# Last attention of an eight-stage block: earlier fold, scores begun among the query products, three weight buffers, transposes one round late

### Which function is being tuned?

```python
def _L3_xattn_ref(q, k, v, Wq, bq, Wk, bk, Wv, bv, interference, amp, Wo, bo):
    def proj(x, W, bias):
        y = x @ W.T + bias
        y = y.reshape(b, s, H, dk, M)
        return jnp.transpose(y, (0, 2, 1, 3, 4))
    qh, kh, vh = (proj(q, Wq, bq), proj(k, Wk, bk), proj(v, Wv, bv))
    def interfere(x):
        return x + 0.1 * amp[0] * jnp.einsum('bhsdi,hij->bhsdj', x, interference)
    qh, kh, vh = (interfere(qh), interfere(kh), interfere(vh))
    scores = jnp.einsum('bhqdm,bhkdm->bhqkm', qh, kh) / math.sqrt(dk)
    weights = jax.nn.softmax(scores, axis=3)
    out = jnp.einsum('bhqkm,bhkdm->bhqdm', weights, vh)
    out = jnp.transpose(out, (0, 2, 1, 3, 4)).reshape(b, s, dm)
    return out @ Wo.T + bo
...
x = x + _L2_ffn_ref(_layernorm(x, axis=-1), ...)
x = x + _L3_xattn_ref(_layernorm(x, axis=-1), ctx_4096, ctx_4096, ...)
x = x + _L3_ffn_ref(_layernorm(x, axis=-1), ...)
```

### What was edited?

The mixing matrices are built in `ffn2`, and the fold waits for the last read of the dense sums there instead of the end of the stage. The first key products stand ahead of the transposes of x; the queries are made two by two, with the first scores behind the first two. The weights get three buffers for a time that rotate through free places. A round's transposes and value product are issued one round later than before. The next stage's first weights are loaded in two parts, behind the last value tiles, which are now made at round 14 and no more at round 12.

```diff
 def ffn2(m):
     def sync(sp):
...
+        sp.dma_start(f(ASG, D).bitcast(I32), dram["assign"]).then_inc(asg_in.sem, 16)
+        m.load(sp, SM3, dram["small3"], m.sm3_in)
         m.load(sp, W3, dram["attn3"], m.w3_in)
         m.load(sp, WO3, dram["wo3"], m.wo3_in)
-        m.load(sp, SM3, dram["small3"], m.sm3_in)
-        sp.dma_start(f(ASG, D).bitcast(I32), dram["assign"]).then_inc(asg_in.sem, 16)
     def vector(v):
...
+        v.wait_ge(*m.sm3_in(16))
+        m.own(v, v.tensor_scalar(f(SI, 16), f(SM3 + 12, 16), 0.1, f(SM3 + 28, 1), ALU.mult, ALU.mult))
+        for T in range(DC):
+            mix = f(MIX + T * P, P)
...
+            s = v.tensor_scalar(f(BVB + T * P, P), f(ONES, P), f(SM3 + 8 + T, 1), None, ALU.mult)
+        s.then_inc(m.mix_done.sem, 1)
-    m.end = x_done(NT)
+    m.end, m.y_read = x_done(NT), y_done(NT)

 def attn3(m):
+    PR = [R + 2048, R + 6144, R + 4096] + [(XT, R + 6144, XT + 2048)[j % 3] for j in range(3, NU)]
     def sync(sp):
...
         sp.wait_ge(*vx_done(2 * DC))
-        m.load(sp, W1, dram["w1"], m.w1_in)
+        m.load(sp, W1, dram["w1"][:, 0:3 * INTER], m.w1_in)
+        sp.wait_ge(*turn_mm(4 * 13 + 4))
+        m.load(sp, W1 + 3 * INTER, dram["w1"][:, 3 * INTER:], m.w1_last)
     def tensor(pe):
-        pe.wait_ge(*start)
-        pe.wait_ge(*mix_done(1))
+        pe.wait_ge(*m.y_read)
+        pe.wait_ge(*m.mix_done(1))
...
+        for h in range(2):
+            pe.wait_ge(*vn_out(h + 1))
+            k_rows(0, h, h, range(DC))
         for t in range(NT):
+            b = 2 + t % 6
...
+            turn4(m, pe, b, f(XN + t * D, D)).then_inc(m.turned.sem, 1)
         pe.wait_ge(*m.xt_done(32 + NT))
-        for i in range(DC * 2):
...
-            s.then_inc(q_mm.sem, 1)
-        k_rows(0, 0, range(DC))
-        k_rows(0, 1, range(DC))
+        q_rows(0)
+        q_rows(1)
         score(0)
+        for i in range(2, 4):
+            q_rows(i)
         score(1)
+        for i in range(4, 6):
+            q_rows(i)
         for j in range(NU):
             if j + 2 < NU:
                 score(j + 2)
-            for h in range(4):
-                turn(j, h)
+            if j:
+                for h in range(4):
+                    turn(j - 1, h)
+            else:
+                q_rows(6)
+                q_rows(7)
             if T + 1 < DC:
...
                 k_rows(T + 1, u // 2, 7, range(2 * (u % 2), 2 * (u % 2) + 2))
-            times_v(j)
+            if j:
+                times_v(j - 1)
+        for h in range(4):
+            turn(NU - 1, h)
+        times_v(NU - 1)
     def vector(v):
         def top(j):
...
-            if j >= 2:
-                v.wait_ge(*turn_mm(4 * (j - 1)))
+            if j >= 3:
+                v.wait_ge(*turn_mm(4 * (j - 2)))
+            if j == 3:
+                v.wait_ge(*q_mm(8))
     def scalar(act):
+        act.wait_ge(*mask_bias(1))
+        keys(0, 0, 0)
+        keys(0, 1, 1)
...
+        for i in range(6):
+            queries(i)
+        exps(0)
         for j in range(NU):
+            if j == 0:
+                queries(6)
+                queries(7)
             if j + 1 < NU:
                 exps(j + 1)
-            if j:
-                keep(j - 1)
-            if u == 0:
-                values(T, 1)
-            for h in range(4):
...
-                act.activation(f(PT + h * 512, 512), bank[:, 4 + h % 2, :], ACT.Copy).then_inc(turn_out.sem, 1)
+            if j >= 2:
+                keep(j - 2)
+            if u == 0:
+                values(T, 0)
+            if u == 2:
+                values(T, 1)
+            if j:
+                turned(j - 1)
+            if T + 1 < DC and u % 2:
+                keys(T + 1, u // 2)
```

More of the change, by code:

```diff
@@ L1554 @@
 C1S, C1H = W0, W0 + 384
+MIX, SI, BVB = R + 11296, R + 8736, R + 6144
 def ffn2(m):
@@ L1571, in ffn2 @@
     start = m.end
-    m.ONES = ONES
+    m.mix_done = m.sem("attn3_mix")
     def sync(sp):
@@ L1622, in vector @@
         v.tensor_scalar(f(AHOT, D), f(ASG, D), m.const("posid")[:, 0:1], None, ALU.is_equal).then_inc(ahot_done.sem, 1)
+        v.wait_ge(*m.sm3_in(16))
+        m.own(v, v.tensor_scalar(f(SI, 16), f(SM3 + 12, 16), 0.1, f(SM3 + 28, 1), ALU.mult, ALU.mult))
+        for T in range(DC):
+            mix = f(MIX + T * P, P)
+            m.own(v, v.tensor_tensor(mix.rearrange("p (a b) -> p a b", b=M3),
+                                     m.const("block4").rearrange("p (a b) -> p a b", b=M3),
+                                     f(SI + 4 * T, M3).unsqueeze(1).broadcast_to([P, P // M3, M3]), ALU.mult))
+            v.tensor_tensor(mix, mix, m.const("ident"), ALU.add)
+            s = v.tensor_scalar(f(BVB + T * P, P), f(ONES, P), f(SM3 + 8 + T, 1), None, ALU.mult)
+        s.then_inc(m.mix_done.sem, 1)
         dt, top8 = f(DT, 512, NT, NCL), f(QSEL, NT)
@@ L1676, in attn3 @@
     f, A, bank, dram = m.f, m.A, m.bank, m.dram
-    MIX, SI, BQK, BKM, BVB, BVS = R + 11296, R + 8736, R + 8760, R + 8768, R + 6144, R + 6656
+    BQK, BKM, BVS = R + 8760, R + 8768, R + 6656
     FW = {"k": R + 24576, "q": R + 26624, "v": R + 28672}
     KX, QT, VN, OT, XN = R + 12288, R + 16384, C, R + 20480, R + 20480
-    VX, PT, PR, VD, W1 = R + 26624, R + 8832, XT, R, R
+    VX, PT, VD, W1 = R + 26624, R + 8832, R, R
     UN = 4
     NU = DC * UN
+    PR = [R + 2048, R + 6144, R + 4096] + [(XT, R + 6144, XT + 2048)[j % 3] for j in range(3, NU)]
     scale3 = 8 ** -0.5
-    m.w1_in, vd_in = m.sem("ffn3_w1_in"), m.sem("attn3_vd_in")
-    mix_done, fold_mm, fold_out, bias_mm, bias_out, mask_bias = (
-        m.sem(f"attn3_{n}") for n in ("mix", "fold_mm", "fold_out", "bias_mm", "bias_out", "mask_bias"))
+    m.w1_in, m.w1_last, vd_in = m.sem("ffn3_w1_in"), m.sem("ffn3_w1_last"), m.sem("attn3_vd_in")
+    fold_mm, fold_out, bias_mm, bias_out, mask_bias = (
+        m.sem(f"attn3_{n}") for n in ("fold_mm", "fold_out", "bias_mm", "bias_out", "mask_bias"))
     vn_mm, vn_out, q_mm, q_out, k_mm, k_out, bo_done = (
@@ L1743, in tensor, with k_rows, q_rows @@
             s.then_inc(vn_mm.sem, 1)
[L1744 to L1748, removed]
-        for i in range(DC * 2):
-            T, h = i // 2, i % 2
-            for c in range(DC):
-                s = mm(pe, bank[:, i, :], f(FW["q"] + c * D + T * P, P), f(XT + c * N + h * HALF, HALF), c, DC)
-            s.then_inc(q_mm.sem, 1)
[L1755 to L1762, removed]
+        def k_rows(T, h, b, chunks):
             for c in chunks:
-                s = mm(pe, bank[:, 7, :], f(FW["k"] + c * D + T * P, P), f(CT + c * N + h * HALF, HALF), c, DC)
+                s = mm(pe, bank[:, b, :], f(FW["k"] + c * D + T * P, P), f(CT + c * N + h * HALF, HALF), c, DC)
             if chunks[-1] == DC - 1:
                 s.then_inc(k_mm.sem, 1)
+        def q_rows(i):
+            T, h = i // 2, i % 2
+            if i >= 4:
+                pe.wait_ge(*q_out(i - 3))
+            for c in range(DC):
+                s = mm(pe, bank[:, 4 + i % 4, :], f(FW["q"] + c * D + T * P, P), f(XT + c * N + h * HALF, HALF), c, DC)
+            s.then_inc(q_mm.sem, 1)
+        for h in range(2):
+            pe.wait_ge(*vn_out(h + 1))
+            k_rows(0, h, h, range(DC))
+        for t in range(NT):
+            b = 2 + t % 6
+            if t < 6:
+                pe.wait_ge(*vn_out(b + 1))
+            else:
+                pe.wait_ge(*m.xt_done(32 + t - 5))
+            pe.wait_ge(*m.xn_done(40 + t + 1))
+            turn4(m, pe, b, f(XN + t * D, D)).then_inc(m.turned.sem, 1)
+        pe.wait_ge(*m.xt_done(32 + NT))
         def score(j):
@@ L1770, in score @@
             pe.wait_ge(*k_out(2 * T + u // 2 + 1))
+            pe.wait_ge(*q_out(2 * T + u // 2 + 1))
             if j:
@@ L1773, in score @@
             else:
-                pe.wait_ge(*q_out(8))
+                pe.wait_ge(*k_out(2))
             for p in range(2):
@@ L1787, in turn @@
                 pe.wait_ge(*turn_out(4 * j + h - 1))
+            else:
+                pe.wait_ge(*q_out(5 + h))
             for x in range(4):
-                s = pe.transpose(bank[:, 4 + h % 2, x * P:(x + 1) * P], f(PR + j % 2 * 2048 + (h * 4 + x) * P, P),
+                s = pe.transpose(bank[:, 4 + h % 2, x * P:(x + 1) * P], f(PR[j] + (h * 4 + x) * P, P),
                                  m.const("ident"))
@@ L1798, in times_v @@
                 pe.wait_ge(*ot_done(j))
+            else:
+                pe.wait_ge(*q_out(7))
             for p in range(2):
@@ L1815, in tensor @@
                 score(j + 2)
-            for h in range(4):
-                turn(j, h)
-            if T + 1 < DC:
-                k_rows(T + 1, u // 2, range(2 * (u % 2), 2 * (u % 2) + 2))
-            times_v(j)
-    def vector(v):
[L1823 to L1832, removed]
+            if j:
+                for h in range(4):
+                    turn(j - 1, h)
+            else:
+                q_rows(6)
+                q_rows(7)
+            if T + 1 < DC:
+                if u % 2 == 0:
```

(66 more changed lines are left out.)

### What does the profiler show before the change?

One profiled execution on the slowest core, in us unless ns is written; L12 is line 12 of the kernel. 1 busy time (PEld: TensorE's weight loads), 2 busy tenths in 40 slices (PEclk: granted clock), 3 DMA queues, 4 the chain that ended last, 5 costly groups with the idle time before them and its releaser, 6 DMA issues.

```text
span 1876.2 us, 21082 instructions
## 1 busy us (share of the span) xinstructions
PE 1643.7 (88%) x8794; PEld 1177.4 (63%) x8794; DVE 1023.8 (55%) x1327; ACT 504.7 (27%) x743; POOL 579.2 (31%) x370
## 2 busy tenths in 40 slices
PE   8879989997899599999989999997879576688998
PEld 2254368884588277777777777776454344447887
DVE  6987652234534545546455454555440566466666
ACT  4220020005312132323233232331012565540010
POOL 4827622113443123313133131320120233372121
PEclk9979899998999788999999999998889788799999
DMA  2000041002000210101101011002001111210000
GB/s 114 1 1 1 0 158 50 19 1 118 12 1 1 91 55 23 57 1 57 34 23 34 23 57 34 1 1 100 38 1 22 24 24 24 108 65 6 12 12 17
DMA packets 17872, 66.47 MB, mean 35 GB/s; under 512 B 1425, under 2 KB 9745, under 8 KB 13169
## 3 DMA queue, kind: packets, MB, share of 16 engines
q1 hardware_dynamic: 17776, 65.12, 10.0%
HBM read 58.82 MB, written 2.10 MB: 32 GB/s over the span
## 4 chain that ended last, share of the span: by engine, by line
PE 65%; DVE 18%; POOL 8%; issue 4%; ACT 3%; DMA 1%; SPq 0%; DVEq 0%; ACTq 0%; POOLq 0%
PE banks L270 40%; PE banks L264 19%; POOL arena L1521 3%; DVE arena L1365 2%; POOL arena L1955 2%; PE banks L1789 2%; DVE arena L1857 2%; PE banks L392 2%; DVE arena L435 1%; DVE arena L234 1%; POOL w_lo L2231 1%; POOL arena L1526 1%; POOL grouped_split L1540 1%; ACT arena L1455 1%; ACT arena L1454 1%
## 5 line engine op out<-in xcount | busy, mean ns | idle before, releaser
L270 PE MATMUL banks<-grouped_split 128*128 128x512 f32 x1536 | 390.6, 408 | 11.7 <-DVE grouped_split L1393 8.4
L270 PEld LDWEIGHTS banks<-grouped_split 128*128 128x128 f32 x1536 | 291.7, 195 | 79.2 <-DVE grouped_split L1393 9.4
L1521 POOL TENSOR_TENSOR arena<-arena,grouped 128x512 f32<-128x512 f32 x80 | 105.0, 1317 | 402.0 <-ACT arena L1455 402.0
L270 PE MATMUL banks<-experts_split 128*128 128x512 f32 (+1 forms) x792 | 180.0, 389 | 1.9 <-DVE experts_split L620 1.9
L270 PEld LDWEIGHTS banks<-experts_split 128*128 128x128 f32 (+1 forms) x792 | 146.1, 185 | 35.1 <-DVE experts_split L617 2.1
L1361 DVE TENSOR_TENSOR arena<-banks,grouped 128x512 f32<-128x512 f32 x80 | 54.6, 683 | 169.7 <-ACT arena L1455 169.7
L1365 DVE TENSOR_TENSOR arena<-arena 128x512 f32<-128x512 f32 x80 | 88.4, 1105 | 64.5 <-POOL arena L1521 63.7
L264 PE MATMUL banks<-dense 128*32 128x64 f32 (+4 forms) x1738 | 88.5, 307 | 38.6 <-ACT dense L1892 10.9
L264 PEld LDWEIGHTS banks<-arena 128*128 128x128 f32 x624 | 94.4, 215 | 28.5 <-issue 19.1
L264 PE MATMUL banks<-arena 128*128 128x64 f32 (+1 forms) x624 | 104.1, 319 | 8.5 <-DMA arena<-in_c 6.5
L648 DVE SCALAR_TENSOR_TENSOR arena<-banks,experts,arena 128x512 f32<-128x512 f32 x64 | 47.8, 750 | 111.3 <-PE banks L270 111.3
(11 more groups left out here) (276 smaller groups left out, 3008.4 us busy)
## 6 DMA issues: line engine op xcount, KB each, us to landing
grouped<-in_attn SPq DMA_DIRECT2D x16, 1024.0 KB, 5.0
experts<-in_expert SPq DMA_DIRECT2D x8, 1024.0 KB, 4.9
dense<-in_w SPq DMA_DIRECT2D x2, 3584.0 KB, 11.9
linear<-in_ffn SPq DMA_DIRECT2D x1, 4096.0 KB, 15.0
grouped<-in_attn SPq DMA_DIRECT2D x8, 512.0 KB, 3.6
dense<-arena SPq DMA_DIRECT2D x16, 256.0 KB, 4.5
dense<-in_attn SPq DMA_DIRECT2D x1, 3072.0 KB, 12.5
arena<-in_c SPq DMA_DIRECT2D x2, 1024.0 KB, 6.2
```

Of the source, the lines that this page charges most:

```text
L270: s = pe.matmul(dst, lhsT=lhsT[i], rhs=rhs[j], start=(k == 0 and x == 0), stop=(k == n - 1 and x == 2))
L1521: g_.tensor_tensor(rot, rot, f(SIN + h * HALF, HALF), ALU.mult).then_inc(rot_sin.sem, 1)
```

### How long did it take before?

| | |
|---|---|
| median of 3 runs | 1878.28 us (1871.68 to 1878.3) |
| the profiled execution's own time | 1877.51 us |
| its span | 1876.2 us |
| mean granted clock of TensorE | 0.933 |
| PE busy | 1643.7 us (88%) |
| DVE busy | 1023.8 us (55%) |
| ACT busy | 504.7 us (27%) |
| POOL busy | 579.2 us (31%) |

### Faster or slower?

Change in run time: -2.6%.

| | before | after |
|---|---|---|
| median | 1878.29 us (1871.68 to 1884.78, 4 runs) | 1831.18 us (1826.96 to 1831.94, 4 runs) |
| span of the profiled execution | 1876.2 us | 1830.6 us |
| granted clock, mean of the span | 0.933 | 0.942 |

The ratio is 0.9742, with a 95% interval of 0.9713 to 0.977: the kernel became 47 us faster, where 26 were forecast and 1837 us was the lower bound. In the kernel after L1810 are the transposes (L1789 before), L1881 the subtraction (L1850), L1876 the maximum (L1847), L1888 the sum (L1857), L1918 the key copies (L1892), L1945 the copies of the transposed weights.

The account below looks back on a forecast made before the run. It took the order of work in the last attention as the bound: TensorE up to the first scores, then a loop through all engines. 11 us ahead plus 15 us in the rounds made 26 us, so 1852 us, range 1837 to 1867.

Parts of the forecast that it names:

- Step 1: Ahead of the last attention's scores: mixing matrices built earlier let the fold start behind the last dense sums, gaining 6 us.
- Step 2: Last attention's front: first scores move from 1455.74 to near 1432, first transposes from 1476.77 to about 1466; 11 of 24 us kept.
- Step 3: Last attention's fifteen rounds: a third buffer removes the subtraction's wait, key copies still hold scores; 10.3 to 9.3 us, 15 us in all.
- Step 4: Next stage's weights: their later load should still land before their use; no gain or loss was counted.
- The way to no gain: Rounds: TensorE, ScalarE and keys in fixed orders keep 10.3 us or reach 11, returning the first 11 us: 1878 us; within 0.5% 0.07.

### Why the forecast had the direction and missed the size

**The main cause of the result is the third buffer of weights.** With two buffers VectorE's subtraction for a round could only begin when TensorE had transposed the weights of two rounds before, which lay in the same buffer. Those transposes waited for GpSimd's division, the division for VectorE's sum, and the sum stood in VectorE's order behind the subtraction of the round between. So a loop closed through VectorE, GpSimd and TensorE. One turn of it in the chain of the kernel before (L1857 is the sum, L1955 the division, L1789 the transposes):

```profile
1480.78 2.15 issue
1482.92 2.29 DVE arena L1857
...
1485.67 3.77 POOL arena L1955 x2
...
1489.48 1.98 PE banks L1789 x8
...
1491.62 2.15 issue
```

The 2.15 us are the subtraction itself (it began at 1480.72), and one turn is 10.84 us; the mean round was 10.62. ScalarE's exp for this sum had ended at 1474.10. In the fifteen rounds ScalarE stands on this chain only from 1557.47 to 1564.41 us and with one copy of 0.61 us, so the loop did not run through all engines, which is what the forecast had taken.

With everything ahead of the rounds as after, but two buffers and the transposes in their own place, the kernel took 1865.16 us and its rounds 162.0 us; with the third buffer put in, and nothing else, 1841.34 us and 134.4 us. That is 27.5 us by the traces and 23.8 us by the medians. Issuing the transposes a round late took another 6.3 us off the rounds, by the traces, and the earlier first transposes gave 16.6 us. From the 50.4 us of these three go 2.6, since two-buffer rounds behind the new front are longer than before (162.0 against 159.4 us), and the 2.1 us by which the stage ahead began later in the profiled execution: 45.7 us, against 45.6 between the two spans.

The forecast was 21 us short. Some 16 of them lie in the rounds, where 15 us were forecast and 30.8 came ((10.29 - 8.24) x 15), and 5.6 ahead of them.

**Step 1, the fold starts 6 us earlier: right.** The 4.39 us that the chain called "issue" was read as VectorE building the mixing matrices. The timeline before bears it out: of these operations the last began at 1369.95 us, and TensorE's fold at 1370.33. After, the fold begins at 1365.93; measured from the start of the stage ahead, that is 6.5 us earlier.

**Step 2, the first transposes come 11 us earlier: right in kind, too small.** It said that the first scores move forward by 24 us and that six of the eight query products, which now fall among the first rounds, give 13 of them back. One row was misread: the piece of the chain at 1455.74 us holds key products ahead of the scores, and the scores themselves began at 1459.38. After, they begin at 1434.02. Measured from the start of the stage ahead, the scores come 27.5 us earlier and the transposes 16.6, so 10.9 us were given back and not 13. With all eight query products put back ahead of the first scores the first transposes came 13.2 us later, and the time was 1844.96 us.

**Step 3, a round falls from 10.3 to 9.3 us: this step failed.** On the same measure, from the end of the first transposes to the end of the last in fifteen rounds, it fell to 8.24 us ((1589.69 - 1466.08) / 15). The forecast said that VectorE's own passes, about 7.5 us, wouldn't be reached, since the key copies wait for key products and hold the next scores. They do, but only in every other round of the first three groups of heads. Of the last twelve rounds, five take 9.94 to 10.76 us; the seven others take 7.05 to 8.07, and five of these at most 7.20, with VectorE busy almost from end to end. The 9.3 us was an estimate that no rows add up to, and it put one price on all rounds. The row of the key copies counts 24 of them, and four go together, so six rounds of the sixteen pay for them. With the later key copies and the waits for them left out, and their products kept, the long rounds fell to 7.95 to 8.40 us and the kernel to 1822.95 us.

How the key copies make a round long is seen on ScalarE, in the timeline after:

```profile
1504.42 2.78 ACT L1918 ACTIVATE dense<-banks,dense,arena 128x512 f32<-128x512 f32 x4 [1.12 <-PE banks L264]
1507.08 1.92 ACT L1938 ACTIVATE dense<-dense 128x2048 f32<-128x2048 f32 x1
1508.88 0.39 ACT L1950 ACTIVATE dense<-banks 128x256 f32<-128x256 f32 x1
1509.15 1.71 ACT L1930 ACTIVATE dense<-dense,arena 128x256 f32<-128x256 f32 x4
1510.74 1.09 ACT L1945 ACTIVATE dense<-banks 128x512 f32<-128x512 f32 x2
```

and on TensorE:

```profile
1507.26 1.12 PE L264 MATMUL banks<-dense 32*64 32x256 f32 x32 [1.84 <-ACT dense L1918]
1508.31 1.09 PE L1810 MATMUL banks<-arena 128*128 128x128 f32 x8
1511.48 1.12 PE L1810 MATMUL banks<-arena 128*128 128x128 f32 x8 [2.08 <-POOL arena L1995]
```

The key copies end at 1507.20. The scores begin behind them, after 1.84 us of idle time. ScalarE's exp, value copies and transposed copies follow in its fixed order, so two of the four transposed copies begin only at 1510.74, and the second half of the transposes at 1511.48. The profile names GpSimd for that last wait; its first division of the round began at 1507.72, that of the round being transposed was over by 1504.4, and the second half needs the two banks that ScalarE empties at 1510.74, so it is ScalarE's. The subtraction at 1512.71 waits for these transposes.

Of such fixed orders the Trainium skill, PSUM — Partial Sum Buffer, section "Engine vs sequencer instructions", says that the queues of ScalarE, VectorE and GpSimd are strictly first in, first out, and that matmuls start and complete in program order. The trace agrees: with the transposes on time and three buffers, the transposes at 1505.95 us waited for GpSimd, and the scores, which stand behind them in TensorE's order, began only at 1511.64; VectorE's maximum waited 1.15 us for them.

**Step 4, the next stage's weights still land in time: right, as far as the times show.** From the output projection to the end it is 240.2 us after, and 240.0 before.

**The way to no gain, that fixed orders hold the round at 10.3 us or lengthen it**, came half true with two buffers. With the front alone changed, the mean round between subtractions stayed long, 10.78 us against 10.62 before, but of the 16.7 us won ahead of the rounds only 2.6 were given back, and that kernel was still 10.4 us faster than the kernel before on the same chip. The third buffer is what shortened the rounds.

### What carries over to other kernels?

Where a buffer's release closes a loop through several engines, one more buffer can be worth at most the whole loop less the busiest engine's own work (here 10.6 us a round less 7.05, so 3.6 us; the buffer alone gave 1.9 of it, from 10.78 to 8.92); estimate the new round by that engine first, and only then add the waits that stay. Count in which rounds each of them falls: a wait in every other round is half a wait. A stage's serial front (here the queries) can run under the first rounds of the next loop when that loop leaves TensorE idle, and most of the overlap is kept (here about 11 of 13 us).

### What did the runs show of the hardware?

TensorE's clock went up with the shorter rounds, which the forecast had not counted. A view by windows (us, busy time of PE, PEld, DVE, ACT and POOL, then TensorE's granted clock, DMA share and GB/s) of two stretches of the kernel before with transposes:

```profile
1509.10:1512.30 3.20, 3.16 (x15) 2.73 (x16) 0.15 (x1) 1.34 (x3) 1.84 (x1) 0.54 0.00 0
...
1519.60:1523.00 3.40, 3.40 (x15) 2.97 (x16) 1.10 (x1) 2.73 (x6) 1.80 (x1) 0.50 0.24 52
```

and three of the kernel after:

```profile
1500.00:1502.50 2.50, 2.16 (x25) 1.77 (x17) 2.47 (x3) 1.58 (x4) 1.85 (x1) 1.00 0.00 0
...
1508.30:1512.40 4.10, 2.02 (x24) 1.73 (x17) 2.29 (x1) 3.78 (x9) 3.18 (x2) 1.00 0.05 12
...
1527.80:1529.60 1.80, 1.80 (x9) 1.80 (x10) 0.00 (x0) 0.94 (x2) 0.67 (x1) 0.50 0.00 0
```

Before, TensorE had been idle 3.22 us ahead of the stretch at 1509.10, and the transposes ran at half clock; the median of one was 421 ns over all rounds. After, they mostly ran at the full clock, with a median of 273 ns, though not in the stretch at 1527.80, ahead of which TensorE had waited 2.08 us. From 1480 to 1580 us the mean granted clock was 0.84 before, 0.86 with two buffers, 0.94 with three on time and 0.93 after. The Trainium skill, TensorE: Matmul & The Clock Gate, section "What's actually happening", names two states, 1.2 and 2.4 GHz; the windows agree, with 0.50 and 1.00. What the clock gave is an estimate: before, the second half of GpSimd's division ended at 1510.94 (begun at 1507.18, 3.76 us) and the subtraction began 1.75 us later; after, the second half of the transposes began at 1511.48, and the subtraction 1.23 us later. Half a microsecond in each of 14 rounds would be 7 of the 31 us; no run separates it from the buffer.
